# Three cross-attention stages: half of attend moved ahead of the next scores, queries moved behind the second transposes, two PSUM banks laid out anew

## The chip, the cores and the metric

The kernel runs on one core of one Trainium2 chip. The metric is the device time of one execution, in microseconds. Before the change it is 2495.28 us, the median of three runs (2491.23 to 2499.16).

## The reference

Four transformer layers work on `x` (64 batches of 128 rows, 128 wide). The first three are cross-attentions with 16 heads of 8 and with 77 keys from the context. What they compute, shortened to one batch:

```python
# layer 0 (stage A0): causal mask; no output projection
s = causal(q @ k.T / sqrt(8));  att = softmax(s) @ v
x = layernorm(att + x)
# layer 1 (stage A1): scores times given weights, given mask, output projection
s = where(mask, -inf, (q @ k.T / sqrt(8)) * weights)
x = layernorm(x + (softmax(s) @ v) @ Wo + bo)
# layer 2 (stage A2): mask by key, output projection
s = where(keymask == 0, -1e20, q @ k.T) / sqrt(128)
x = layernorm(x + (softmax(s) @ v) @ Wo + bo)
```

Feed-forward stages (F0, F2) follow layers 0 and 2. The fourth layer is self-attention with its own feed-forward stage (A3, F3). These have no part in the change.

## The kernel before

The program goes through the stages A0, F0, A1, A2, F2, A3, F3 in this order. In a cross-attention stage it takes the 64 batches one by one. Each engine has its own instruction stream, written out by hand: `step(b, has)` in `cross_tensor` (TensorE), `cross_scalar` (ScalarE), `cross_vector` (VectorE), `cross_gpsimd` (POOL, called GpSimd in the code) and `cross_sync` (the DMA queue, SP). `drive` calls `step` for every batch, with the first and last ones written out and the middle ones in a loop that is unrolled by four. Nothing schedules by itself: the order in `step` is the order on the engine, and semaphores hold the engines together. A name such as `pT_made` is an event, raised by the instruction that makes a value, and `pT_kept` the one that says it has been copied out of PSUM.

One step works on several batches at once, as in a pipeline. On TensorE, step b does:

- the scores of batch b+1 (`scores`, L648; in A0 on top of causal masks that it adds first, L630 and L645; in A2 with a key bias, L654), into PSUM banks 0 to 3;
- attend for b-1 (`attend`, L683): probabilities times values, 16 passes per half of the heads, four column groups side by side;
- in A1 and A2 the transpose of the normalised output of b-2 (`transpose_o`, L705) and its projection (`project_out`, L709);
- the transposes of the probabilities of b in two halves of eight heads (`transpose_p`, L666). Both halves use the banks 4 and 5, called `two`; so the second half waits until ScalarE's `keep_pT` (L754) has copied the first;
- the transposes that bring attend's result back to rows (`back`, L697);
- keys of b+2 (L620), values of b+1 (L623), queries of b+2 (`project_queries`, L616) and the transpose of x of b+3 (`transpose_x`, L612).

The banks 6 and 7 hold the small results. `att_bank` (7) has attend's output, the queries (`Q_COL`) and the transposed x (`X_COL`). `out_bank` (6) has the transposed output (`OT_COL`), its projection (`O_COL`) and what `back` writes (`BACK_COL`). Two engines don't use one bank at the same time, so several waits are there only because two values share a bank. For example `attend` waits until the transposed x has been copied, and `invert` on VectorE until the output projection is done.

ScalarE copies out of PSUM: attend's result (`keep_att`, L807), the transposed output (`keep_oT`, L813), both halves of the probabilities (L754), keys, values, queries (`keep_q`, L788 or L786) and x (`keep_xT`, L776). It also computes the exponentials (`exps`, L749). In A1 it builds the blocked keys in four instructions (`block_keys`, L769) and centres the layer norm (`centre`, L800).

VectorE takes the maxima and subtracts them (`peak` L853 and `shift` L858 in A0 and A2; in A1 `weigh` L866, `mask` L871, `peak_masked` L879). It normalises what `back` has made (`invert` L906, `normalise` L913), adds the residual (`sums` L925) and gathers the statistics (L929, L933). In A2 it prepares the key bias (`key_bias`, L896). POOL subtracts the maxima in A1 (`shift`, L992), and does the rest of the layer norm.

## Time and profile before

| what | value |
|---|---|
| median of three runs | 2495.28 us |
| profiled execution, its own time | 2491.23 us |
| span of the profile (first to last instruction) | 2489.5 us |
| TensorE matmuls busy | 2309.8 us, 93% of the span |
| VectorE busy | 1890.8 us, 76% |
| ScalarE busy | 1498.7 us, 60% |
| POOL busy | 1559.8 us, 63% |
| mean granted clock of TensorE | 0.982 of full speed |

The busy time is an average over seven stages with different limits. A0 lies before 385 us, A1 between 530 and 930 us, A2 between 935 and 1320 us of the span. TensorE's matmuls overlap one another in the profile: each begins while the one ahead is still passing through, so distances from start to start tell its pace, and a duration tells how long one result takes. In a row of the trace in order of time, the bracket at the end gives the idle time of the engine before it and what ended it.

### The profile page before, as it was taken

The page shows a single profiled execution, that of the slowest core. Times are in us where ns is not written, and L with a number is a line of the kernel's source. Part 1 is how long each engine was busy: PE and PEld are TensorE (multiplying, and loading weights), DVE is VectorE, ACT ScalarE, POOL GpSimd, SP SyncE. Part 2 cuts the span into 40 slices and gives each one's busy share as a digit, 9 for nine tenths or more (in the row PEclk, how much of TensorE's full clock was granted, in tenths as well). Part 3 has the DMA queues.
Part 4 walks back from the last instruction along what each step waited for, and adds up shares of the span by engine and source line. Part 5 has one row for each costly group of instructions (what it writes and reads, how often), then busy time and mean ns, then how long its engine had stood idle before and what let it go on. Part 6 is the DMA issues. An engine that isn't in the chain of part 4 may idle for free.

```text
span 2489.5 us, 83367 instructions
## 1 busy us (share of the span) xinstructions
PE 2309.8 (93%) x26926; PEld 1812.6 (73%) x26926; DVE 1890.8 (76%) x4003; ACT 1498.7 (60%) x3407; POOL 1559.8 (63%) x2438
## 2 busy tenths in 40 slices
PE   6999998978888888999998979999999999999899
PEld 4777777966666666777777867777777777777587
DVE  4777772169999985777775668888888888888566
ACT  4777775569898984888884524444444444444333
POOL 2666663139999992666666766666666666666332
PEclk9999999989999997999999989999999999999999
DMA  4111112245555541222221223333333333333111
GB/s 124 43 42 43 42 42 57 70 138 165 163 159 161 163 122 40 50 51 51 51 47 55 67 68 95 92 96 97 96 94 94 95 94 93 94 94 92 46 57 55
DMA packets 443043, 211.78 MB, mean 85 GB/s; under 512 B 206400, under 2 KB 433856, under 8 KB 442816
## 3 DMA queue, kind: packets, MB, share of 16 engines
q1 hardware_dynamic: 442944, 210.51, 31.9%
q8 instruction: 56, 0.92, 0.2%
q14 instruction: 43, 0.35, 0.1%
HBM read 113.36 MB, written 29.88 MB: 58 GB/s over the span
## 4 chain that ended last, share of the span: by engine, by line
PE 62%; POOL 15%; issue 7%; SPq 7%; ACT 3%; DVE 3%; DMA 1%; POOLq 1%; DVEq 0%; ACTq 0%
PE bank L666 10%; PE bank L1435 8%; PE bank L1395 8%; POOL sb_region L992 5%; PE bank L1132 5%; PE bank L683 5%; PE bank L648 4%; PE bank L1146 4%; PE bank L1463 4%; ACT sb_pT L754 3%; PE bank L1445 2%; PE bank L1421 2%; SPq L1337 2%; SPq L1340 2%; POOL sb_mean_shift L1013 2%
## 5 line engine op out<-in xcount | busy, mean ns | idle before, releaser
L666 PE MATMUL bank<-sb_ident,sb_region 128*77 128x128 f32 x3072 | 412.9, 278 | 57.1 <-ACT sb_pT L754 53.5
L754 ACT ACTIVATE sb_pT<-bank 77x1024 f32<-77x1024 f32 x384 | 391.6, 1020 | 81.5 <-PE bank L666 80.5
L666 PEld LDWEIGHTS bank<-sb_ident,sb_region 128*77 128x77 f32 x3072 | 348.0, 150 | 111.8 <-issue 107.8
L1525 ACT ACTIVATE sb_l<-sb_l 128x640 f32<-128x640 f32 x128 | 94.5, 738 | 386.2 <-DVE sb_l L1573 386.2
L853 DVE TENSOR_REDUCE sb_max<-bank 128x8 f32<-128x616 f32 x256 | 203.4, 795 | 149.2 <-PE bank L648 81.4
L749 ACT ACTIVATE sb_region<-sb_region 128x616 f32<-128x616 f32 x384 | 277.0, 722 | 25.4 <-POOL sb_region L992 25.4
L1646 POOL TENSOR_TENSOR sb_pn<-sb_l,sb_r_all 128x512 f32<-128x512 f32 x128 | 134.5, 1051 | 233.4 <-DVE sb_r_all L1583 228.3
L1395 PE MATMUL bank<-sb_region,sb_wqkv 128*128 128x128 f32 x2048 | 254.0, 278 | 1.0 <-ACT sb_region L1534 0.8
L1435 PE MATMUL bank<-sb_wvo,sb_region 128*64 128x512 f32 x1024 | 247.9, 605 | 0.0
L1395 PEld LDWEIGHTS bank<-sb_region,sb_wqkv 128*128 128x128 f32 x2048 | 242.5, 194 | 3.4 <-ACT sb_region L1534 1.3
L683 PEld LDWEIGHTS bank<-sb_pT,sb_v 77*32 77x32 f32 x6144 | 152.3, 109 | 92.7 <-issue 73.0
L683 PE MATMUL bank<-sb_pT,sb_v 77*32 77x128 f32 x6144 | 216.2, 277 | 3.8 <-ACT sb_pT L754 3.6
L858 DVE TENSOR_TENSOR sb_region<-bank,sb_max 128x616 f32<-128x616 f32 x256 | 204.7, 800 | 11.7
L1637 POOL TENSOR_TENSOR sb_region<-sb_region 128x512 f32<-128x512 f32 x128 | 162.5, 1270 | 77.5 <-PE bank L1421 63.3
L648 PE MATMUL bank<-sb_region,sb_qT 32*128 32x308 f32 x1536 | 157.4, 479 | 34.7 <-ACT sb_region L769 21.0
L1463 PEld LDWEIGHTS bank<-sb_region,sb_pT 128*64 128x64 f32 x2048 | 121.7, 137 | 78.0 <-issue 68.3
L1181 ACT ACTIVATE sb_fh<-bank,sb_L_xattn_ffb 128x256 f32<-128x256 f32 x256 | 109.4, 472 | 113.4 <-PE bank L1132 113.4
L1002 POOL TENSOR_TENSOR sb_var<-sb_mv,sb_ln_eps 128x1 f32<-128x1 f32 x192 | 68.0, 354 | 172.2 <-DVE sb_mv L933 172.2
L1561 DVE TENSOR_TENSOR sb_region<-bank,sb_cosT 128x512 f32<-128x512 f32 x256 | 172.8, 675 | 4.0 <-PE bank L1395 4.0
L1509 ACT ACTIVATE sb_region<-bank 128x512 f32<-128x512 f32 x256 | 151.1, 592 | 40.6 <-PE bank L1435 31.4
L1561 DVE TENSOR_TENSOR sb_region<-bank,sb_sinT 128x512 f32<-128x512 f32 x256 | 174.3, 681 | 0.0
L992 POOL TENSOR_TENSOR sb_region<-sb_region,sb_max 128x616 f32<-128x616 f32 x128 | 158.9, 1241 | 22.3 <-DVE sb_max L879 22.3
(183 smaller groups left out, 5632.9 us busy)
## 6 DMA issues: line engine op xcount, KB each, us to landing
sb_region<-in_side SPq DMA_DIRECT2D x64, 616.0 KB, 3.8
sb_pT<-sb_region SPq DMA_DIRECT2D x512, 64.0 KB, 2.1
sb_kF<-sb_region SPq DMA_DIRECT2D x512, 64.0 KB, 2.1
scratch_after_A<-sb_y SPq DMA_DIRECT2D x256, 64.0 KB, 1.7
sb_fx<-scratch_after_A SPq DMA_DIRECT2D x96, 128.0 KB, 2.1
sb_mask<-in_mask SPq DMA_DIRECT2D x64, 154.0 KB, 2.3
sb_x<-scratch_after_F SPq DMA_DIRECT2D x128, 64.0 KB, 1.9
sb_ctx<-in_ctxT SPq DMA_DIRECT2D x192, 38.5 KB, 1.8
```

Source lines behind the costliest of these rows:

```text
L648: mm = nc.tensor.matmul(bank[c][:, 0:QC], qT_s[b.par][rows, :], kblk_s[b.par][rows, :], start=(ph != "A0"), stop=(ph != "A2"))
L666: mm = nc.tensor.transpose(two[0:C, h * T:(h + 1) * T], p_s[b.par][:, head * C:(head + 1) * C], ident[:])
L683: mm = nc.tensor.matmul(att_bank[32 * i:32 * i + 32, k * T:(k + 1) * T], v_s[b.par][:, first:first + 32], pT_s[k][:, h * T:(h + 1) * T], s ...
L749: nc.scalar.activation(half(p_s[b.par], k), half(p_s[b.par], k), ACT.Exp, scale=SCALE[ph]).then_inc(exp_made.sem(b), 1)
L754: nc.scalar.activation(pT_s[k][:], two[0:C, :], ACT.Copy).then_inc(pT_kept.sem(b), 1)
L853: nc.vector.tensor_reduce(dst, by_bank_and_head(scores_half(k)), AX.X, ALU.max).then_inc(max_made.sem(b), 1)
L858: nc.vector.tensor_tensor(by_bank_and_head(by_bank(half(p_s[b.par], k))), by_bank_and_head(scores_half(k)), spread_max(k), ALU.subtract).t ...
L992: nc.gpsimd.tensor_tensor(by_head(half(p_s[b.par], k)), by_head(half(p_s[b.par], k)), spread(max_s[:, 8 * k:8 * k + 8], C), ALU.subtract)\
L1395: mm = nc.tensor.matmul(rope_bank[eo][:, n * T:(n + 1) * T], wqkv[:, col:col + 128], xnT_s[b.lap], start=True, stop=True)
L1435: mm = nc.tensor.matmul(vo_banks[g][r * SEG:(r + 1) * SEG, :], xnT_s[b.lap][:, g * SEG:(g + 1) * SEG], wvo[:, (2 * h + r) * HC * D:(2 * h ...
L1463: nc.tensor.matmul(out3_bank[g * SEG:(g + 1) * SEG, 0:D], pT_s3[h][:, c * T + g * SEG:c * T + (g + 1) * SEG], vo_s[h][:, (g * HC + c) * D: ...
L1561: ins = nc.vector.tensor_tensor(part[what][eo].rearrange("p (n t) -> p n t", t=T), src, table[:].unsqueeze(1).to_broadcast([128, BLOCKS, T ...
```

## The change

The banks are laid out anew: `att_bank` holds attend's output and the output's transpose and projection, `out_bank` holds queries, transposed x and what `back` writes. The waits follow from that. The queries' projection now waits until the output of b-1 is normalised (`o_made`), `back` waits for the copy of x, `keep_att` on ScalarE for the output's transpose, and the first half of attend for the sum of the batch two before it. `invert` loses its wait for the projection.

Then four orders change. On TensorE the second half of the transposes stands ahead of queries and x, and the first half of attend for batch b is issued at the end of step b, where it was at the start of step b+1 (behind the scores). On ScalarE in A1, `centre` and the second `keep_pT` stand ahead of `keep_q` and `keep_xT`; in A0 and A2 the first `exps` stands ahead of them. On VectorE in A0 and A2, `invert`, `normalise` and `sums` stand between the two halves of the maxima, and the statistics move to the front of the next step. POOL and the DMA queue keep their order.

```diff
-        Q_COL, X_COL = 2 * T, 3 * T
-        OT_COL, O_COL, BACK_COL = 0, T, 2 * T
+        Q_COL, X_COL, BACK_COL = 0, T, 2 * T
+        OT_COL, O_COL = 2 * T, 3 * T
...
-            def attend(b, k, columns=None):
+            def attend(b, k):
...
-                    if columns:
-                        pe.wait_ge(xT_kept.sem(columns), xT_kept.count(ph, columns))
+                    if ph != "A0" and (b + -2).exists:
+                        pe.wait_ge(sum_made.sem(b + -2), sum_made.count(ph, b + -2))
...
-            def back(b):
+            def back(b, columns):
                 pe.wait_ge(att_kept.sem(b), att_kept.count(ph, b))
-                if (b + -1).exists:
-                    if ph == "A0":
-                        pe.wait_ge(o_made.sem(b + -1), o_made.count(ph, b + -1))
-                    else:
-                        pe.wait_ge(oT_kept.sem(b + -1), oT_kept.count(ph, b + -1))
+                if columns:
+                    pe.wait_ge(xT_kept.sem(columns), xT_kept.count(ph, columns))
...
-                    attend(b + -1, 0, b + 2 if has(2) else None)
                     attend(b + -1, 1)
...
+                if has(0):
+                    transpose_p(b, 1)
+
+                if has(-1):
+                    pe.wait_ge(o_made.sem(b + -1), o_made.count(ph, b + -1))
+                elif has(3) and not has(2):
                     out_banks_left(b + 3)
                 if has(2):
                     project_queries(b + 2)
                 if has(3):
                     transpose_x(b + 3)
-                if has(0):
-                    transpose_p(b, 1)
                 if has(2) and ph == "A0":
                     mask_early(b + 2, b + 1 if has(1) else None)
+                if has(0):
+                    attend(b, 0)
...
             def keep_att(b):
                 act.wait_ge(att_made.sem(b), att_made.count(ph, b, 1))
+                if ph != "A0" and (b + -1).exists:
+                    act.wait_ge(oT_made.sem(b + -1), oT_made.count(ph, b + -1))
...
+                if weighted:
+                    if has(-3):
+                        centre(b + -3)
+                    if has(0):
+                        keep_pT(b, 1)
+                else:
+                    if has(1):
+                        keep_v(b + 1)
+                        exps(b + 1, 0)
                 if has(2):
                     keep_q(b + 2, b + 3 if has(3) else None)
                 if has(3):
                     keep_xT(b + 3)
-                if has(-3) and weighted:
-                    centre(b + -3)
-                if has(1) and not weighted:
-                    exps(b + 1, 0)
-                if has(0):
+                if has(0) and not weighted:
                     keep_pT(b, 1)
...
             def invert(b):
-                if ph != "A0" and (b + -1).exists:
-                    dve.wait_ge(proj_made.sem(b + -1), proj_made.count(ph, b + -1))
...
+                if has(-3):
+                    statistics(b + -3)
                 if has(1):
                     peak(b + 1, 0)
...
                 if has(1):
                     shift(b + 1, 0)
-                    peak(b + 1, 1)
-                    shift(b + 1, 1)
                 if has(-1):
                     invert(b + -1)
                     normalise(b + -1)
                 if has(-2):
                     sums(b + -2)
+                if has(1):
+                    peak(b + 1, 1)
+                    shift(b + 1, 1)
                 if has(2) and ph == "A2":
                     key_bias(b + 2)
-                if has(-2):
-                    statistics(b + -2)
```

TensorE, one step of A0 in the steady part, before (L648 scores, L683 attend, L666 transposes of the probabilities, L697 back, L620 keys, L623 values, L616 queries, L612 x, L630 and L645 causal masks):

```order
L648 MATMUL bank<-sb_region,sb_qT 128x308 x4
L683 MATMUL bank<-sb_pT,sb_v 32x128 x16
L666 MATMUL bank<-sb_ident,sb_region 77x128 x8
L697 MATMUL bank<-sb_ident,sb_region 128x128 x2
L620 MATMUL bank<-sb_ctx,sb_L_xattn_wk 128x77
L623 MATMUL bank<-sb_L_xattn_wv,sb_ctx 77x128
L616 MATMUL bank<-sb_xT,sb_L_xattn_wq 128x128
L612 MATMUL bank<-sb_ident,sb_x 128x128
L666 MATMUL bank<-sb_ident,sb_region 77x128 x8
L630 MATMUL bank<-sb_causal,sb_identb 128x308 x2
L645 MATMUL bank<-sb_causal,sb_identb 128x308 x2
```

The same step now (attend is L682, back is L693):

```order
L648 MATMUL bank<-sb_region,sb_qT 128x308 x4
L682 MATMUL bank<-sb_pT,sb_v 32x128 x8
L666 MATMUL bank<-sb_ident,sb_region 77x128 x8
L693 MATMUL bank<-sb_ident,sb_region 128x128 x2
L620 MATMUL bank<-sb_ctx,sb_L_xattn_wk 128x77
L623 MATMUL bank<-sb_L_xattn_wv,sb_ctx 77x128
L666 MATMUL bank<-sb_ident,sb_region 77x128 x8
L616 MATMUL bank<-sb_xT,sb_L_xattn_wq 128x128
L612 MATMUL bank<-sb_ident,sb_x 128x128
L630 MATMUL bank<-sb_causal,sb_identb 128x308 x2
L682 MATMUL bank<-sb_pT,sb_v 32x128 x8
L645 MATMUL bank<-sb_causal,sb_identb 128x308 x2
```

Queries and x have moved behind the second eight transposes, and half of attend stands between the two pairs of masks.

ScalarE, one step of A1 in the steady part, before (L807 attend's result, L813 transposed output, L749 exponentials, L754 halves of the probabilities, L769 blocked keys, L788 queries, L776 x, L800 centre):

```order
L807 ACTIVATE sb_region<-bank 128x256
L813 ACTIVATE sb_oT<-bank 128x128
L749 ACTIVATE sb_region<-sb_region 128x616
L754 ACTIVATE sb_pT<-bank 77x1024
L769 ACTIVATE sb_region<-bank,sb_key_bias_rows,sb_rowmask 128x77 x4
L788 ACTIVATE sb_qT<-bank,sb_L_xattn_bq 128x128
L776 ACTIVATE sb_xT<-bank 128x128
L800 ACTIVATE sb_z<-sb_t,sb_mean_shift,sb_rstd 128x128
L754 ACTIVATE sb_pT<-bank 77x1024
L749 ACTIVATE sb_region<-sb_region 128x616
```

The same step now (L809 is attend's result, L815 the transposed output):

```order
L809 ACTIVATE sb_region<-bank 128x256
L815 ACTIVATE sb_oT<-bank 128x128
L749 ACTIVATE sb_region<-sb_region 128x616
L754 ACTIVATE sb_pT<-bank 77x1024
L769 ACTIVATE sb_region<-bank,sb_key_bias_rows,sb_rowmask 128x77 x4
L800 ACTIVATE sb_z<-sb_t,sb_mean_shift,sb_rstd 128x128
L754 ACTIVATE sb_pT<-bank 77x1024
L788 ACTIVATE sb_qT<-bank,sb_L_xattn_bq 128x128
L776 ACTIVATE sb_xT<-bank 128x128
L749 ACTIVATE sb_region<-sb_region 128x616
```

The eviction of the queries has gone from ahead of centre and the second half of the probabilities to behind both.

VectorE, one step of A2 in the steady part, before (L853 maxima, L933 and L929 statistics, L858 shift, L906 reciprocal, L913 normalise, L925 sum, L896 key bias):

```order
L853 TENSOR_REDUCE sb_max<-bank 128x8
L933 BN_AGGR sb_mv<-sb_stats 128x2
L858 TENSOR_TENSOR sb_region<-bank,sb_max 128x616
L853 TENSOR_REDUCE sb_max<-bank 128x8
L858 TENSOR_TENSOR sb_region<-bank,sb_max 128x616
L906 RECIPROCAL sb_rden<-bank 128x16
L913 TENSOR_TENSOR sb_o<-bank,sb_rden 128x128
L925 TENSOR_TENSOR sb_t<-bank,sb_xb 128x128
L896 TENSOR_SCALAR sb_keybias<-sb_keymask 128x77
L929 BN_STATS sb_stats<-sb_t 128x6
```

The same step now (the lines are L931, L858, L935, L863, L908, L915, L927 and L901):

```order
L931 BN_STATS sb_stats<-sb_t 128x6
L858 TENSOR_REDUCE sb_max<-bank 128x8
L935 BN_AGGR sb_mv<-sb_stats 128x2
L863 TENSOR_TENSOR sb_region<-bank,sb_max 128x616
L908 RECIPROCAL sb_rden<-bank 128x16
L915 TENSOR_TENSOR sb_o<-bank,sb_rden 128x128
L927 TENSOR_TENSOR sb_t<-bank,sb_xb 128x128
L858 TENSOR_REDUCE sb_max<-bank 128x8
L863 TENSOR_TENSOR sb_region<-bank,sb_max 128x616
L901 TENSOR_SCALAR sb_keybias<-sb_keymask 128x77
```

Reciprocal, normalise and sum now stand between the two halves of the maxima, and the statistics ahead of the first.

## Rows read from the trace of the kernel before

**Rows 1.** Stretches: us, PE, PEld, DVE, ACT, POOL busy (instructions), clock, DMA, GB/s.

```profile
100.00:370.00 270.00, 257.20 (x3350) 199.85 (x3351) 213.85 (x484) 208.96 (x435) 173.74 (x338) 1.00 0.16 42
560.00:900.00 340.00, 284.74 (x3652) 219.42 (x3644) 320.01 (x649) 306.29 (x701) 316.12 (x430) 1.00 0.55 163
1020.00:1290.00 270.00, 265.36 (x3596) 212.19 (x3595) 213.30 (x500) 220.86 (x500) 177.04 (x350) 1.00 0.22 51
```

**Rows 2.** In order of time, A0: start, duration, engine, line, instruction [idle before].

```profile
202.93 1.10 PE L666 MATMUL bank<-sb_ident,sb_region 128*77 128x128 f32 x8
...
204.06 1.02 ACT L754 ACTIVATE sb_pT<-bank 77x1024 f32<-77x1024 f32 x1 [0.53 <-PE bank L666]
...
204.48 0.39 PE L616 MATMUL bank<-sb_xT,sb_L_xattn_wq 128*128 128x128 f32 x2
...
204.71 0.27 PE L612 MATMUL bank<-sb_ident,sb_x 128*128 128x128 f32 x1
...
205.23 1.07 PE L666 MATMUL bank<-sb_ident,sb_region 128*77 128x128 f32 x8 [0.25 <-ACT sb_pT L754]
...
206.13 0.42 PE L630 MATMUL bank<-sb_causal,sb_identb 128*128 128x308 bf16 x2
...
206.40 0.42 PE L645 MATMUL bank<-sb_causal,sb_identb 128*128 128x308 bf16 x2
...
206.75 0.80 PE L648 MATMUL bank<-sb_region,sb_qT 32*128 32x308 f32 x8
...
207.48 1.08 PE L683 MATMUL bank<-sb_pT,sb_v 77*32 77x128 f32 x32
...
208.49 1.10 PE L666 MATMUL bank<-sb_ident,sb_region 128*77 128x128 f32 x8
```

**Rows 3.** In order of time, one step of A1 on ScalarE and TensorE.

```profile
750.01 0.33 PE L705 MATMUL bank<-sb_ident,sb_o 128*128 128x128 f32 x1
...
750.23 0.38 ACT L807 ACTIVATE sb_region<-bank 128x256 f32<-128x256 f32 x1 [0.24 <-PE bank L683]
750.51 0.27 ACT L813 ACTIVATE sb_oT<-bank 128x128 f32<-128x128 f32 x1
...
751.24 0.72 ACT L749 ACTIVATE sb_region<-sb_region 128x616 f32<-128x616 f32 x1 [0.46 <-POOL sb_region L992]
...
751.86 1.00 ACT L754 ACTIVATE sb_pT<-bank 77x1024 f32<-77x1024 f32 x1
...
752.77 1.31 ACT L769 ACTIVATE sb_region<-bank,sb_key_bias_rows,sb_rowmask 128x77 f32<-128x77 f32 x4
...
753.96 0.37 ACT L788 ACTIVATE sb_qT<-bank,sb_L_xattn_bq 128x128 f32<-128x128 f32 x1
...
754.37 0.50 ACT L800 ACTIVATE sb_z<-sb_t,sb_mean_shift,sb_rstd 128x128 f32<-128x128 f32 x1
...
754.55 0.80 PE L648 MATMUL bank<-sb_region,sb_qT 32*128 32x308 f32 x8 [0.47 <-ACT sb_region L769]
754.75 1.03 ACT L754 ACTIVATE sb_pT<-bank 77x1024 f32<-77x1024 f32 x1
```

**Rows 4.** In order of time, one step of A2 on TensorE and VectorE.

```profile
1151.58 0.80 PE L648 MATMUL bank<-sb_region,sb_qT 32*128 32x308 f32 x8
...
1152.56 0.80 DVE L853 TENSOR_REDUCE sb_max<-bank 128x8 f32<-128x616 f32 x1 [1.04 <-PE bank L654]
...
1154.22 0.79 DVE L853 TENSOR_REDUCE sb_max<-bank 128x8 f32<-128x616 f32 x1
...
1154.50 0.38 PE L697 MATMUL bank<-sb_ident,sb_region 128*128 128x128 f32 x2
...
1155.94 1.07 PE L666 MATMUL bank<-sb_ident,sb_region 128*77 128x128 f32 x8
...
1156.72 0.20 DVE L896 TENSOR_SCALAR sb_keybias<-sb_keymask 128x77 bf16<-128x77 int32 x1
...
1157.08 0.80 PE L648 MATMUL bank<-sb_region,sb_qT 32*128 32x308 f32 x8
```

31 lines of the change are left out of this document (14 added, 17 removed).

## The prediction, before the changed kernel ran

> **What bounds the kernel now.** I read the profile from the outside in: the busy time by stretch first, then what TensorE and ScalarE waited for, then one batch of each stage instruction by instruction. Only the three cross-attention stages A0, A1 and A2 run the changed code; the other stages are the same in both programs.
>
> The stretches of [rows 1] are the steady middles of A0, A1 and A2. The length of a step (one batch) follows from their instruction counts: ScalarE executes 9 instructions per batch in A0, 13 in A1, 10 in A2. So A0 takes 270 / (435/9) = 5.59 us a batch, A1 340 / (701/13) = 6.31 us, A2 270 / (500/10) = 5.40 us. In A0 and A2 TensorE is busy 95% and 98% of the time. In A1 it is POOL, 316 of 340 us (93%); VectorE has 94%, ScalarE 90% and TensorE only 84%. A share alone doesn't name the bound, since each stage is a ring: the engines hand a batch round, and the step is as long as the slowest closed loop.
>
> In A0 the loop is visible in [rows 2]. TensorE turns the probabilities of a batch in two halves of eight transposes (L666), and both halves use the same two PSUM banks, so the second must wait until ScalarE has copied the first out (L754, 1.02 us). First half at 202.93, copy from 204.06 to 205.08, second half at 205.23: 2.30 us from one to the other, and the profile puts an idle 0.25 us before the second down to that copy. Whatever TensorE does inside these 2.30 us is free up to the stall. The other part of the ring, from 205.23 to the next first half at 208.49, is 3.26 us of TensorE work back to back: second transposes, causal masks, scores, attend. The step shown is 2.30 + 3.26 = 5.56 us, the mean of the stage 5.59.
>
> In A1 ScalarE waits 0.46 us for POOL before the exponentials, and TensorE's scores wait 0.47 us for ScalarE [rows 3]. In A2 the next scores (1157.08) start 0.16 us after VectorE has ended the key bias (1156.92) and 0.24 us later than eight transposes at 0.11 us need after 1155.94 [rows 4]: TensorE's loop and VectorE's chain are about equally long.
>
> **The change, part by part.** No arithmetic is added or removed; it is all order, waits, and which PSUM bank holds what.
>
> *(a) Queries and x transpose go behind the second transposes.* They start at 204.48 and 204.71, inside the free 2.30 us, and take 0.23 + 0.11 = 0.34 us (0.11 is the spacing of 128-column passes, 0.90/8 between 205.23 and 206.13) [rows 2]. The copy that ends the stall doesn't come sooner by moving them: it starts when the first transposes end. So the 2.30 stays 2.30 with 0.34 more stall in it, and the 3.26 grows by 0.34. Cost: +0.34 us a batch in A0, as much in A2's TensorE loop.
>
> *(b) Attend is split.* Half of it (L683, 16 of 32 passes) moves from behind the scores to the end of the step before. Both places lie between second and next first transposes, so its work costs nothing. But TensorE now changes between full, row-split and column-split matmuls more often. What a change costs can be read as a gap. Attend is 32 passes in four columns of the array, 8 rounds of 0.11 us or 0.90, and from its start to the next transposes 1.01 us pass (207.48 to 208.49): 0.11 us too much. From masks to scores it is 0.35 us (206.40 to 206.75) against 0.27 from mask pair to mask pair: 0.08 [rows 2]. Again, transposes to scores in A2 is 1.14 against 0.90, 0.24, part of it the wait for the key bias [rows 4]. The change from full to column-split is nowhere in the trace. Bounds for each added change: 0 to 0.24; I take 0.10, the nearest rows. A0 gets two (masks to attend, attend to mask): +0.21. A2 gets two and loses the 0.24: about -0.03. A0: 0.34 + 0.21 = +0.55 a batch, bounds 0.34 and 0.34 + 2 x 0.24 = 0.82.
>
> The Trainium skill, in TensorEngine Tiling (Array Packing), Key Properties, says that changing the tiling mode drains TensorE, which speaks against splitting attend; the gaps of 0.08 and 0.11 us in [rows 2] agree with it. Without any such drain the forecast would be some 13 us lower, with it as in the text.
>
> *(c) VectorE's order in A0 and A2.* Invert, normalise and sum move from behind the second maximum and shift to before them; the statistics move to the front, where VectorE idles 1.04 us waiting for the scores [rows 4], so they cost nothing. The moved three must wait for the back transposes. In A2, with the scores' start as zero (1151.58), VectorE is free for its next instruction at 1154.22, i.e. 2.64. The back transposes end at 1154.50 + 0.38 = 3.30; half an attend earlier (0.44) that is 2.86, and 0.03 us until VectorE sees it (as ScalarE sees the end of transposes, 204.03, at 204.06 in [rows 2]): 2.89. That inserts 0.25 us of waiting, and all that follows moves: the key bias ended at 5.34 (1156.92), now 5.59, and with the 0.16 us to the next scores the step is 5.75 us. TensorE's own loop gives 5.40 + 0.34 - 0.03 = 5.71, nearly the same. I take +0.35 for A2, bounds +0.10 (switches free, their 0.24 gone, VectorE not binding) and +0.58 (0.34 + 2 x 0.24 - 0.24 on TensorE). In A0 the same three instructions and the same wait give about what they give in A2, which stays under TensorE's 6.14 us.
>
> *(d) ScalarE's order in A1.* Queries and x eviction now come after centre and after the second copy, since the queries are made later. The scores of the next batch need the queries' eviction, the copy of the attend result needs those scores and the attend behind them, and everything else of the batch stands behind that copy in ScalarE's queue. Walk round this loop with the spacings of [rows 3], zero at the scores. Attend starts at 0.73 [rows 2], its remaining four rounds and the gap take 0.57, so the o transpose starts at 1.30 and takes 0.33 us [rows 3]; the attend eviction, which now waits for it (same bank), starts 0.03 later at 1.66. The next start after it: oT eviction +0.28; exponentials +0.17 (0.27 long, less the 0.1 by which neighbours overlap); first copy +0.62; block keys +0.91; centre +1.19; second copy +0.38; queries +0.91, at 6.12. Their eviction takes 0.37 us, and scores started 0.22 us after its end (754.33 to 754.55): 6.71 us. Before, it stood ahead of centre and second copy, 1.29 us sooner, and the slack of the loop went into the wait for POOL. So A1: 6.71 - 6.31 = +0.40. The lower bound is 0 (POOL keeps the stage at its old length), the upper +0.86 (the 0.46 us of waiting for POOL comes back in full, at centre or the exponentials). The new wait ahead of the queries' projection (the batch before must be normalised) has x transpose, half an attend and the next scores queued behind it; the queries are projected at about 4.7 (first copy 2.77 to 3.77, then eight transposes) and evicted at 6.12, so up to 1.1 us of it is hidden. POOL's and SP's instructions keep their order, and loads run three batches ahead.
>
> *The sum.* 63 step intervals in each stage: A0 63 x 0.55 = 35 us, A1 63 x 0.40 = 25 us, A2 63 x 0.35 = 22 us, together 82. The profiled execution took 2491.23 us (span 2489.5 plus 1.7 around it), so 2573; it was the fastest of the three shown, 4 us under their median, so 2577 us against 2495.28, 3.3% slower. With all lower bounds 63 x 0.44 = 28 us (2523), with all upper ones 63 x 2.26 = 142 us (2637).
>
> **Rivals.**
> 1. *A1 doesn't grow.* POOL is 93% busy there and may remain the bound, if block keys and the copies are less tight on ScalarE than my walk has them. For it: POOL's share. Against: the walk is closed, and without any wait for POOL in it is already above 6.31. Then 35 + 22 = 57 us, 2552. Chance 0.12.
> 2. *Faster, through A1.* TensorE is idle 16% of the time there [rows 1], and in the new order half an attend fills the time before the scores. If ScalarE evicted the queries before TensorE came to the scores, the wait would go, and the stage would shrink to POOL's 93%: 7% of 404 us, 28 us, if A0 and A2 came out even, as they would if the copy between the halves ended 0.34 us sooner: 2467. It decides on one number: queries' eviction ended under 6.09 us after the scores (6.31 less 0.22). The walk says 6.49. Chance 0.09.
> 3. *No change.* The stalls only change place (the 0.34 moved is work that TensorE would otherwise have idled for elsewhere). For it: the total of TensorE's work is the same. Against: the 3.26 us part of the ring has no idle time to fill in [rows 2]. 2495. Chance 0.05.
> 4. *Much slower.* TensorE idles more: A1 would have it busy for 5.28 us (284.74 over 53.9 batches) of 6.71, 79%. If it fell from its 2.4 GHz level to 1.2 GHz there, 5.28 us of work a batch would be 10.6 us, and 63 x 3.9 = 245 us come on top: 2820. Against: 84% busy in A1 had a granted clock of 1.00 [rows 1]. Chance 0.02; another 0.04 for milder delays above 2628 us.
>
> The Trainium skill, in TensorE: Matmul & The Clock Gate, HAM oscillation, tells of kernels whose clock falls because TensorE idles between groups of matmuls; by that rule rival 4 would hold, and the trace speaks for the clock staying, since with idle time in every batch of A1 it was never below full in [rows 1].
>
> **How the numbers follow.** The forecast has 0.68: all three stages grow, 2545 to 2615 us, 2577 the likeliest. With 0.12, 0.09, 0.05 and 0.06 for the rivals that is 1. About 0.3%, 7.5 us, is what can be told from no change. Faster is rival 2, 0.09; same is rival 3, 0.05; slower is the rest, 0.86. The range 2515 to 2628 holds the forecast and rival 1 and leaves out 0.2.
>
> **What would show it.** Step (a): in A0 the stall ahead of the second transposes grows from about 0.3 to 0.7 us, the step is 6.1 us and TensorE's busy share falls to about 87%. (b): a gap of about 0.1 us on each side of the early half of attend. (c): in A2 VectorE waits about 0.3 us for the back transposes ahead of the reciprocal, and the step is near 5.8 us. (d): in A1 POOL's share falls to about 88%, the scores wait for the queries' eviction in nearly every batch, and the step is 6.7 us. I am wrong if the first-to-second distance in A0 is clearly under 2.3 us, or if TensorE no longer waits for the queries in A1.

## The result, and the profile after

The changed kernel takes 2589.22 us (median of four runs, 2586.65 to 2593.78) against 2493.26 us for the kernel before. The ratio is 1.0386 with a 95% interval of 1.0356 to 1.0418: 3.9% slower, 96 us. The span of the profiled execution is 2591.4 us against 2489.5.

The stretches of the three stages, in the steady part, as in [rows 1] (us, then busy time of TensorE's matmuls, its weight loads, VectorE, ScalarE and POOL with their instructions, granted clock, DMA share, GB/s):

```profile
100.00:370.00 270.00, 252.45 (x3004) 175.89 (x3002) 186.98 (x434) 192.60 (x392) 156.34 (x305) 1.00 0.15 39
600.00:900.00 300.00, 235.60 (x3016) 179.86 (x3016) 272.25 (x531) 246.66 (x573) 244.96 (x353) 1.00 0.51 151
1100.00:1330.00 230.00, 212.20 (x2801) 162.91 (x2801) 164.94 (x387) 170.88 (x387) 136.33 (x272) 1.00 0.21 47
```

ScalarE's counts give the steps as before: A0 270 / (392/9) = 6.20 us, A1 300 / (573/13) = 6.81, A2 230 / (387/10) = 5.94, against 5.59, 6.31 and 5.40. From the first to the last scores of a stage the trace has 397, 426 and 375 us against 360, 396 and 342: 38, 30 and 33 us, together 101. All the lost time is in the three stages. Note what TensorE's busy time does: in A0 it goes from 95% to 93% while the step grows by 11%, so the share hardly tells the pace. The rows that follow show why: the causal masks that start at 206.37 last until 206.79, past the start of attend at 206.72, so the 0.08 us lost between them is no idle time in the trace.

One step of A0 in order of time, to be held against [rows 2]:

```profile
202.83 1.10 PE L666 MATMUL bank<-sb_ident,sb_region 128*77 128x128 f32 x8
...
204.08 0.45 PE L620 MATMUL bank<-sb_ctx,sb_L_xattn_wk 128*128 128x77 f32 x2
...
204.36 0.39 PE L623 MATMUL bank<-sb_L_xattn_wv,sb_ctx 128*77 128x128 f32 x2
...
205.13 1.07 PE L666 MATMUL bank<-sb_ident,sb_region 128*77 128x128 f32 x8 [0.38 <-ACT sb_pT L754]
...
206.03 0.39 PE L616 MATMUL bank<-sb_xT,sb_L_xattn_wq 128*128 128x128 f32 x2
...
206.26 0.27 PE L612 MATMUL bank<-sb_ident,sb_x 128*128 128x128 f32 x1
...
206.37 0.42 PE L630 MATMUL bank<-sb_causal,sb_identb 128*128 128x308 bf16 x2
...
206.72 0.64 PE L682 MATMUL bank<-sb_pT,sb_v 77*32 77x128 f32 x16
...
207.30 0.43 PE L645 MATMUL bank<-sb_causal,sb_identb 128*128 128x308 bf16 x2
...
207.66 0.80 PE L648 MATMUL bank<-sb_region,sb_qT 32*128 32x308 f32 x8
...
208.40 0.65 PE L682 MATMUL bank<-sb_pT,sb_v 77*32 77x128 f32 x16
...
208.97 0.77 PE L666 MATMUL bank<-sb_ident,sb_region 128*77 128x128 f32 x5
```

From the first transposes (202.83) to the second (205.13) it is 2.30 us, as before, and the second still wait for the copy. TensorE is idle for 0.38 us of them, where it was 0.25: 0.34 us of work left this part, but keys and values (204.08, 204.36) come 1.25 and 1.53 us behind the first transposes, where it was 1.15 and 1.33. Queries and x (206.03, 206.26) now come behind them. From the second transposes to the next first ones it is 3.84 us, where it was 3.26: 0.34 for queries and x, and most of the rest at the early half of attend, 0.35 from mask pair to attend (0.08 over the 0.27 of before) and 0.58 from attend to the next masks (four rounds of 0.11 and 0.14).

One step of A1 on TensorE (L648) and ScalarE, against [rows 3]:

```profile
756.18 0.80 PE L648 MATMUL bank<-sb_region,sb_qT 32*128 32x308 f32 x8 [0.87 <-issue]
...
757.93 0.38 ACT L809 ACTIVATE sb_region<-bank 128x256 f32<-128x256 f32 x1 [1.21 <-PE bank L701]
...
758.98 1.01 ACT L754 ACTIVATE sb_pT<-bank 77x1024 f32<-77x1024 f32 x1
...
759.88 1.33 ACT L769 ACTIVATE sb_region<-bank,sb_key_bias_rows,sb_rowmask 128x77 f32<-128x77 f32 x4
...
761.09 0.51 ACT L800 ACTIVATE sb_z<-sb_t,sb_mean_shift,sb_rstd 128x128 f32<-128x128 f32 x1
...
761.47 1.03 ACT L754 ACTIVATE sb_pT<-bank 77x1024 f32<-77x1024 f32 x1
...
762.37 0.38 ACT L788 ACTIVATE sb_qT<-bank,sb_L_xattn_bq 128x128 f32<-128x128 f32 x1
...
762.95 0.80 PE L648 MATMUL bank<-sb_region,sb_qT 32*128 32x308 f32 x8 [0.83 <-issue]
```

Scores at 756.18, attend's eviction (L809) 1.75 us later, then without a rest the copies, block keys, centre (L800), the second copy and at last the queries (L788), which end at 762.75. The next scores start 0.20 us later. The step is 6.77 us, and each piece of it waits for the one ahead.

One step of A2, against [rows 4]:

```profile
1202.78 0.80 PE L648 MATMUL bank<-sb_region,sb_qT 32*128 32x308 f32 x8
...
1205.67 0.26 DVE L908 RECIPROCAL sb_rden<-bank 128x16 f32<-128x16 f32 x1 [0.29 <-PE bank L693]
...
1207.75 0.27 PE L612 MATMUL bank<-sb_ident,sb_x 128*128 128x128 f32 x1
1207.91 0.19 DVE L901 TENSOR_SCALAR sb_keybias<-sb_keymask 128x77 bf16<-128x77 int32 x1
...
1207.95 0.65 PE L682 MATMUL bank<-sb_pT,sb_v 77*32 77x128 f32 x16
...
1208.08 0.28 ACT L786 ACTIVATE sb_qT<-bank 128x128 f32<-128x128 f32 x1 [0.72 <-PE bank L612]
...
1208.64 0.80 PE L648 MATMUL bank<-sb_region,sb_qT 32*128 32x308 f32 x8
```

VectorE's reciprocal (L908) waits 0.29 us for the back transposes. But the key bias (L901) ends at 1208.10, 0.54 us ahead of the next scores, so it holds nothing. The scores follow 0.69 us behind the early half of attend, which has 0.44 us of rounds, and 0.28 us behind the end of the queries' eviction (L786).

### The profile page after: what moved, and what is told of

Read it like the earlier page. It is cut to its first block and busy times, and to the rows that moved or that the text cites. A ratio compares the mean times of both kernels' runs of the same rounds, so it can differ in the third digit from the quotient of the medians.

```text
span 2591.4 us, 83416 instructions
## 1 busy us (share of the span) xinstructions
PE 2355.9 (91%) x26926; PEld 1806.6 (70%) x26926; DVE 1894.2 (73%) x4003; ACT 1498.3 (58%) x3407; POOL 1539.6 (59%) x2438
## 5 line engine op out<-in xcount | busy, mean ns | idle before, releaser
L666 PE MATMUL bank<-sb_ident,sb_region 128*77 128x128 f32 x3072 | 413.8, 278 | 85.7 <-ACT sb_pT L754 84.8
L666 PEld LDWEIGHTS bank<-sb_ident,sb_region 128*77 128x77 f32 x3072 | 350.2, 151 | 139.9 <-issue 137.7
L754 ACT ACTIVATE sb_pT<-bank 77x1024 f32<-77x1024 f32 x384 | 391.6, 1020 | 67.1 <-PE bank L666 67.0
L858 DVE TENSOR_REDUCE sb_max<-bank 128x8 f32<-128x616 f32 x256 | 203.5, 795 | 205.8 <-PE bank L648 118.0
L749 ACT ACTIVATE sb_region<-sb_region 128x616 f32<-128x616 f32 x384 | 276.8, 721 | 1.4 <-POOL sb_region L995 1.4
L682 PE MATMUL bank<-sb_pT,sb_v 77*32 77x128 f32 x6144 | 248.2, 279 | 3.6 <-ACT sb_pT L754 3.2
L682 PEld LDWEIGHTS bank<-sb_pT,sb_v 77*32 77x32 f32 x6144 | 144.8, 109 | 119.4 <-issue 69.3
L863 DVE TENSOR_TENSOR sb_region<-bank,sb_max 128x616 f32<-128x616 f32 x256 | 204.7, 800 | 11.7
L648 PE MATMUL bank<-sb_region,sb_qT 32*128 32x308 f32 x1536 | 157.4, 479 | 60.1 <-issue 41.6
L1005 POOL TENSOR_TENSOR sb_var<-sb_mv,sb_ln_eps 128x1 f32<-128x1 f32 x192 | 37.0, 193 | 264.7 <-DVE sb_mv L935 264.7
```

The lines of the kernel that those rows point to most:

```text
L648: mm = nc.tensor.matmul(bank[c][:, 0:QC], qT_s[b.par][rows, :], kblk_s[b.par][rows, :], start=(ph != "A0"), stop=(ph != "A2"))
L666: mm = nc.tensor.transpose(two[0:C, h * T:(h + 1) * T], p_s[b.par][:, head * C:(head + 1) * C], ident[:])
L682: mm = nc.tensor.matmul(att_bank[32 * i:32 * i + 32, k * T:(k + 1) * T], v_s[b.par][:, first:first + 32], pT_s[k][:, h * T:(h + 1) * T], s ...
L749: nc.scalar.activation(half(p_s[b.par], k), half(p_s[b.par], k), ACT.Exp, scale=SCALE[ph]).then_inc(exp_made.sem(b), 1)
L754: nc.scalar.activation(pT_s[k][:], two[0:C, :], ACT.Copy).then_inc(pT_kept.sem(b), 1)
L858: nc.vector.tensor_reduce(dst, by_bank_and_head(scores_half(k)), AX.X, ALU.max).then_inc(max_made.sem(b), 1)
```

## The experiments

The length of a step in the table is the distance from the 21st to the 61st scores of the stage in the trace, divided by 40. Layout means the new banks with their waits. The kernel before was run again beside each set and had medians of 2491.39 to 2493.78 us, so differences between medians of two sets are good to some 2 us. Every kernel made from the changed one keeps the first exponentials of A0 and A2 ahead of the queries' eviction on ScalarE, layout only too; no run undoes that alone. VectorE's new order also has, in A0, the sum over the context (one instruction of 0.22 us a batch) at the front of the step; it moves with the rest in each run on VectorE's order.

| kernel | A0 | A1 | A2 | median us | ratio to before, interval |
|---|---|---|---|---|---|
| before | 5.59 | 6.33 | 5.41 | 2493.26 | |
| changed kernel | 6.21 | 6.78 | 5.93 | 2589.22 | 1.0386 (1.0356 to 1.0418) |
| queries first again | 5.95 | 7.41 | 5.65 | 2593.72 | 1.0409 (1.0391 to 1.0426) |
| attend whole again | 6.48 | 8.19 | 6.36 | 2711.27 | 1.088 (1.086 to 1.0899) |
| ScalarE's A1 order back | 6.21 | 6.55 | 5.93 | 2578.37 | 1.0339 (1.0315 to 1.0363) |
| queries first, ScalarE back | 5.95 | 6.41 | 5.65 | 2531.69 | 1.0165 (1.0148 to 1.0182) |
| these two, and attend whole | 5.94 | 6.33 | 5.99 | 2552.42 | 1.0236 (1.0217 to 1.0256) |
| these three, and VectorE back (layout only) | 6.60 | 6.33 | 6.21 | 2599.82 | 1.0424 (1.0408 to 1.044) |
| VectorE's order back | 6.45 | 6.77 | 6.07 | 2614.12 | 1.0486 (1.0467 to 1.0505) |
| before, with VectorE's new order | 5.94 | 6.33 | 6.34 | 2566.76 | 1.0293 (1.0277 to 1.0309) |

**Queries first again (q_first).** The ring theory in the expectations is that of the prediction: a step is as long as its slowest closed loop. The edit is TensorE's step of the changed kernel with the second transposes behind queries and x:

```diff
-                if has(0):
-                    transpose_p(b, 1)
                 if has(-1):
                     pe.wait_ge(o_made.sem(b + -1), o_made.count(ph, b + -1))
...
                     transpose_x(b + 3)
+                if has(0):
+                    transpose_p(b, 1)
```

> The changed kernel with one thing undone: queries and x transpose stand ahead of the second transposes again, in all three stages. Ring theory (each stage is as long as its slowest closed loop): the 0.34 us come back into the gap between the two halves, but the queries must now wait there for the normalised output (VectorE has it 3.2 to 3.5 us after the scores), so not all is won: A0 6.14 to about 5.92 us a step, A2 5.89 to about 5.6, A1 unchanged at 6.77, since there ScalarE's order holds the queries back anyway. Sum -0.22 x 63 - 0.3 x 63 = -33 us, about 2556 us. Rival (each edit has its own price, wherever it stands): -0.34 us in every step of every stage, -64 us, about 2525 us. Second rival (the switches of the array's tiling are the cost, not the queries): no change, 2589 us.

Measured: A0 and A2 as the ring theory had them, 5.95 and 5.65. A1 grew by 0.63 us instead of staying, and ate the gain: 2593.72 us against 2556 expected. First what its loads of the queries waited for in A1 (total us, count, longest us), then one step there in order of time (L616 queries, L666 second transposes, L754 their copy on ScalarE):

```profile
PEld bank L616 <- DVE sb_o L915: 51.6, 40, 1.4
```

```profile
751.34 0.39 PE L623 MATMUL bank<-sb_L_xattn_wv,sb_ctx 128*77 128x128 f32 x2
...
752.88 0.30 PEld L616 LDWEIGHTS bank<-sb_xT,sb_L_xattn_wq 128*128 128x128 f32 x2 [1.39 <-DVE sb_o L915]
752.88 0.49 PE L616 MATMUL bank<-sb_xT,sb_L_xattn_wq 128*128 128x128 f32 x2 [1.16 <-DVE sb_o L915]
...
753.31 1.04 PE L666 MATMUL bank<-sb_ident,sb_region 128*77 128x128 f32 x8
...
754.39 1.02 ACT L754 ACTIVATE sb_pT<-bank 77x1024 f32<-77x1024 f32 x1 [0.62 <-PE bank L666]
```

In A1 VectorE normalises late, so the queries wait 1.16 us for it, and now the second transposes stand behind them, with ScalarE's second copy behind these. In the changed kernel nobody waits there: in the step of A1 shown above VectorE has the output at 760.37, and TensorE comes to the queries at 761.04, behind the second transposes. Putting the second transposes ahead of that wait is worth 0.63 us a step in A1, with ScalarE's order as it is. Both rivals fall by the stages: no stage gained 0.34 us, and the total, which is near that of no effect, is two gains and a loss.

**Attend whole again (attend_whole).**

```diff
                 if has(-1):
+                    attend(b + -1, 0)
                     attend(b + -1, 1)
...
-                if has(0):
-                    attend(b, 0)
```

> The changed kernel with attend whole again, both halves behind the scores. Rival first: splitting costs two more changes of tiling, gaps of 0.08 and 0.14 us in A0; if edits have their own prices, joining gives back 0.2 us a step in A0 and A2 and something in A1: -25 to -38 us, about 2557 us. Ring theory: the split also puts the back transposes and ScalarE's eviction of attend 0.44 us earlier behind the scores, and VectorE's and ScalarE's loops hang on that. Whole, A1's loop on ScalarE grows by 0.44 (6.77 to 7.2 us a step, +28 us), A2's VectorE chain (key bias ended 5.32 after the scores, now 5.76, and 0.2 to the next scores) gives 5.96 (+4 us), A0 about even (+0 to +4 us). Sum about +32 us, 2621 us.

Measured: +122 us, the right sign and four times the size. So the split is no loss within this layout; without it everything that hangs on the back transposes comes later. VectorE's waits ahead of the reciprocal in A0, two steps:

```profile
202.06 0.26 DVE L907 RECIPROCAL sb_rden<-bank 128x16 f32<-128x16 f32 x1 [0.51 <-PE bank L693]
...
208.50 0.26 DVE L907 RECIPROCAL sb_rden<-bank 128x16 f32<-128x16 f32 x1 [0.59 <-PE bank L693]
```

It waits 0.5 to 0.6 us there, where the changed kernel waits 0.16 us in about half the steps and not at all in the others, and the second maximum and the next scores come behind: 6.48 us, not the 6.2 expected. In A1 something else came on top. Three stretches of its trace (columns as above), and TensorE's scores in the first:

```profile
681.50:688.00 6.50, 4.39 (x48) 3.54 (x48) 5.44 (x12) 5.58 (x13) 5.02 (x7) 1.00 0.51 149
688.00:694.00 6.00, 4.23 (x60) 3.58 (x52) 5.77 (x11) 4.76 (x12) 4.29 (x8) 1.00 0.41 134
694.00:701.00 7.00, 6.71 (x57) 5.42 (x58) 3.63 (x8) 3.08 (x8) 3.54 (x6) 0.51 0.44 138
```

```profile
687.03 0.80 PE L648 MATMUL bank<-sb_region,sb_qT 32*128 32x308 f32 x8 [1.59 <-ACT sb_qT L787]
```

From 681.5 to 694 us the granted clock is full, 2.4 GHz; from 694 to 701 it is 0.51, nearly all at the level of 1.2 GHz. The loop had become so long that ahead of the fall TensorE waited for the queries' eviction in one piece of 1.59 us (up to 687.03), and then for 1.45 us (up to 694.28), in which the clock fell. In the kernel with queries first it was idle for as much of a step (busy 5.40 of 7.43 us, against 5.19 of 7.21 in a step at the full clock here), but in pieces of at most 1.16 and 0.96 us, and its clock stayed full. The Trainium skill, in TensorE: Matmul & The Clock Gate, HAM oscillation — how this bites in real kernels, tells of a clock that falls because TensorE idles between groups; this trace agrees in so far as its clock fell in the stage with these idle pieces, again and again, and that of the changed kernel, with pieces of at most 0.98 us, did not. That it was the length of one piece that decided is not shown. The steps of A1 that the fall leaves alone take 7.2 us, as the ring theory said, and the others 9.6. From first to last scores A1 has 507 us against 426; at 7.2 us a step it would have 454. So about 28 of the 81 us are the longer loop, and 53 came with the lower clock.

**ScalarE's A1 order back (a1_scalar_back).**

```diff
-                if weighted:
-                    if has(-3):
-                        centre(b + -3)
-                    if has(0):
-                        keep_pT(b, 1)
-                else:
+                if not weighted:
...
                     keep_xT(b + 3)
-                if has(0) and not weighted:
+                if has(-3) and weighted:
+                    centre(b + -3)
+                if has(0):
                     keep_pT(b, 1)
```

> The changed kernel with ScalarE's order in A1 as before: queries and x evicted ahead of centre and the second copy. TensorE's order stays as changed. Simple theory, as my prediction told it: the order on ScalarE is what lengthened A1, so A1 goes from 6.77 back to about 6.3 us a step, -30 us, 2560 us. Ring theory walked again with the changed TensorE order: the queries come only after the second transposes, so ScalarE waits for them, then evicts x, centres and copies the second half late, and the attend behind the next scores waits for that copy: 6.67 us a step, -6 us, about 2583 us. A0 and A2 unchanged by both.

Measured: A1 6.55, between the two, and 11 us from one kernel to the other, where the simple theory, that of my prediction, had 30 and the ring theory 6. ScalarE now waits for TensorE, which makes queries and x only behind the second transposes.

```profile
703.75 0.37 ACT L788 ACTIVATE sb_qT<-bank,sb_L_xattn_bq 128x128 f32<-128x128 f32 x1 [0.39 <-PE bank L612]
```

**Queries first and ScalarE back (q_first_scalar_back).** The edits of q_first and a1_scalar_back together, in short (that centre and the second copy leave their old place is not shown):

```diff
-                if has(0):
-                    transpose_p(b, 1)
...
                     transpose_x(b + 3)
+                if has(0):
+                    transpose_p(b, 1)
...
                     keep_xT(b + 3)
-                if has(0) and not weighted:
+                if has(-3) and weighted:
+                    centre(b + -3)
+                if has(0):
                     keep_pT(b, 1)
```

> Both undone: TensorE's queries ahead of the second transposes, and ScalarE's order in A1 as before. Ring theory: A0 and A2 as in the run with the queries alone (-33 us); in A1 the two orders only work together, and the loop falls to about 6.2 us so that POOL holds the stage again at 6.3: -30 us more. Sum about -63 us, 2526 us. Rival (prices add up): the gains of the two single runs added, whatever these are.

Measured: 2531.69 us against 2526 expected. In A1 the single edits gave +0.63 and -0.23 us a step, both together -0.37. Prices don't add; a loop is as long as its slowest way round.

**TensorE's order and ScalarE's A1 order back (tensor_scalar_back).** The kernel just above, with attend whole:

```diff
                 if has(-1):
+                    attend(b + -1, 0)
                     attend(b + -1, 1)
...
-                if has(0):
-                    attend(b, 0)
```

> The new bank layout and VectorE's new order, with TensorE's order as before (queries first, attend whole) and ScalarE's A1 order as before. It differs from the run with queries first and ScalarE back (A0 5.90, A1 6.39, A2 5.59 us a step, 2532 us) only in attend being whole. If the split is a cost, joining gives about 0.2 us a step in A0 and A2 back: 2507 us. Ring theory: the back transposes come 0.44 us later, and with them the normalised output, for which queries and (behind them) the second transposes wait, and VectorE's second maximum: A0 about 6.1, A2 about 5.9, A1 6.5 to 6.9 us. Sum +13 + 19 + 20 = about 2585 us. TensorE's clock stays full in A1 if its idle time stays in short pieces.

Measured: 2552.42 us, 20 us more than split, so the split pays here too; but only in A2 (0.34 us a step). A0 stayed even and A1 got 0.08 better, where I had expected 0.15 and more of loss: 33 us too pessimistic.

**VectorE's order back (vector_back).** The changed kernel with VectorE's `step` of the kernel before.

```diff
                 if has(1):
                     shift(b + 1, 0)
+                    peak(b + 1, 1)
+                    shift(b + 1, 1)
                 if has(-1):
                     invert(b + -1)
                     normalise(b + -1)
...
-                if has(1):
-                    peak(b + 1, 1)
-                    shift(b + 1, 1)
```

> The changed kernel with VectorE's order in A0 and A2 as before (both halves of the maxima, then invert, normalise, sum; statistics at the end). My prediction's step (c) says that the new order costs 0.25 us a step in A2 and nothing in A0: then the step of A2 falls from 5.89 to about 5.6 us, -18 us, 2571 us. Ring theory with the traces of the changed kernel: the queries now wait for the normalised output, which the old order makes 4.7 (A0) and 5.0 us (A2) after the scores, while TensorE comes to the queries at 4.5 and 4.75: +0.35 us a step in both, A0 about 6.5, A2 about 6.25, sum +45 us, about 2634 us. Under it the new VectorE order is what the new bank layout needs, not a cost.

Measured: +25 us, A0 6.45, A2 6.07: the sign of the ring theory and half of its 45 us. The new VectorE order is no cost in the changed kernel.

**Layout only (layout_only).** TensorE, ScalarE (but for the first exponentials in A0 and A2) and VectorE in the old order, the banks new. It is tensor_scalar_back with, on top, VectorE's step of the kernel before:

```diff
-                if has(-3):
-                    statistics(b + -3)
                 if has(1):
                     peak(b + 1, 0)
...
                     shift(b + 1, 0)
+                    peak(b + 1, 1)
+                    shift(b + 1, 1)
...
-                if has(1):
-                    peak(b + 1, 1)
-                    shift(b + 1, 1)
...
+                if has(-2):
+                    statistics(b + -2)
```

> The new bank layout with its waits, and all orders of the kernel before, but for ScalarE's first exponentials in A0 and A2. It differs from the run with TensorE and ScalarE back (A0 5.92, A1 6.29, A2 6.02 us a step, 2552 us) only in VectorE's order. The queries must wait for the normalised output, which the old VectorE order makes 4.7 (A0) and 5.0 us (A2) after the scores, while TensorE comes to them at 3.2; second transposes, masks and next scores queue behind. Ring theory: A0 4.86 + 0.33 + 0.91 + 0.62 = 6.7 us, A2 about 6.5 us, A1 unchanged: +50 + 30 = 2632 us. Rival (layout and waits are nearly free, VectorE's new order made the 59 us): 2493 to 2500 us.

Measured: 2599.82 us, 32 below what was expected, A0 6.60 and A2 6.21 us a step. TensorE's largest wait in A0, from the grouped waits (total us, count, longest us):

```profile
PE bank L616 <- DVE sb_o L911: 50.0, 41, 1.3
```

50.0 us in 41 steps: 1.2 us a step for the normalised output. The queries have to wait for it because what VectorE normalises from now lives in the queries' bank. The layout with the old orders is the dearest part, 107 us. It has the moved exponentials in it; the wait of 1.2 us in a step that grew by 1.0 us speaks for the banks.

**VectorE's new order alone (vector_only).** The kernel before, with:

```diff
+                if has(-3):
+                    statistics(b + -3)
                 if has(1):
                     peak(b + 1, 0)
...
                     shift(b + 1, 0)
-                    peak(b + 1, 1)
-                    shift(b + 1, 1)
...
                     sums(b + -2)
+                if has(1):
+                    peak(b + 1, 1)
+                    shift(b + 1, 1)
...
-                if has(-2):
-                    statistics(b + -2)
```

> The kernel before with nothing changed but VectorE's new order in A0 and A2. On the old layout invert waits for the projection of the batch two before and for the back transposes (3.05 us after the scores in A0, 3.5 in A2), and the second maximum and shift, for which the next scores wait, stand behind it. Ring theory: A0 about 6.1, A2 6.2 to 6.4 us a step, +33 and +55 us, 2581 us. Rival (orders on VectorE don't matter, since it idles 1 us a step): 2494 us.

Measured: 2566.76 us, 74 us more than before. VectorE's and TensorE's waits in A2 (total us, count, longest us):

```profile
DVE sb_rden L906 <- PE bank L709: 39.5, 44, 1.0
```

```profile
PE bank L648 <- DVE sb_keybias L896: 43.6, 45, 1.1
```

On the old layout the reciprocal waits 0.9 us a step for the output projection, and the key bias behind it holds the scores. That is A2. A0 has no projection, and there VectorE's chain closes through the masks:

```profile
202.63 0.26 DVE L906 RECIPROCAL sb_rden<-bank 128x16 f32<-128x16 f32 x1 [0.59 <-PE bank L697]
...
204.19 0.80 DVE L858 TENSOR_TENSOR sb_region<-bank,sb_max 128x616 f32<-128x616 f32 x1
...
205.04 0.43 PE L645 MATMUL bank<-sb_causal,sb_identb 128*128 128x308 bf16 x2
```

The reciprocal waits for the back transposes, the second subtraction of the maxima ends at 204.99, and only then can the second pair of masks overwrite the scores; their weight load waits for it in nearly every step of A0 (22.5 us in 45). A0 has 5.94 us a step with this order whether the layout is the old one or the new (tensor_scalar_back). So in A0 the new layout costs nothing once VectorE has its new order, and in A2 it saves 0.35 us a step of what that order costs. Neither half stands alone: layout 107 us, order 74 us, the two together 59.

**Towards a faster kernel.** These start from the kernel before. `bias_on_tensor` takes POOL's residual addition out of A1, adds the output bias by one more matmul, and leaves POOL an addition on 128x1 in its place; the residual's load moves behind the mask's load and waits for the sum two batches before:

```diff
+                mm = nc.tensor.matmul(out_bank[:, O_COL:O_COL + D], oT_s[b.par][:], w["wo"][:], start=True, stop=(ph != "A1"))
+                if ph == "A1":
+                    mm = nc.tensor.matmul(out_bank[:, O_COL:O_COL + D], ident[:], w["bo"][:], start=False, stop=True)
+                mm.then_inc(proj_made.sem(b), 1)
...
-                nc.vector.tensor_tensor(t_s[b.par][:], src, xb_s[b.par][:], ALU.add).then_inc(sum_made.sem(b), 1)
+                nc.vector.tensor_tensor(t_s[b.par][:], src, (xr_s if ph == "A1" else xb_s)[b.par][:], ALU.add).then_inc(sum_made.sem(b), 1)
...
                     if has(-3):
                         rstd(b + -3)
                         wait_earlier(pool, z_made, ph, b + -3, 2)
-                    if has(-1):
-                        residual(b + -1)
+                        nc.gpsimd.tensor_tensor(spare[:], ln_eps[:, 0:1], ln_eps[:, 0:1], ALU.add)
```

> The kernel before, with one thing taken off POOL in A1: the output bias is added on TensorE by a matmul with the identity behind the output projection, VectorE's sum reads the loaded residual directly, and POOL's residual addition (0.45 us a batch) is replaced by an addition on 128x1 (about 0.2 us with its wait). A0 and A2 keep theirs. It asks what holds A1 at 6.31 us a step before the change. If POOL (93% busy) together with VectorE's masks, which never run beside POOL's operations without one of them being lengthened, is the bound: 0.25 to 0.45 us a step less, 6.31 to about 6.0, -18 us, 2474 us. If the loop over scores, ScalarE and VectorE is as long by itself, as VectorE's 94% suggests: at most -4 us, 2488 us.

Measured: 2485.71 us, ratio 0.9966 (0.9956 to 0.9977), 0.3% faster than the kernel before; A1 6.20 us a step. The gain is 0.13, not 0.3 us. A stretch of A1, columns as above:

```profile
600.00:900.00 300.00, 267.77 (x3381) 208.46 (x3380) 292.84 (x582) 276.08 (x629) 242.06 (x389) 1.00 0.55 165
```

POOL is down to 81%, VectorE up to 98%, so VectorE is likely what holds the stage next; no run takes work off it. `key_bias_early` moves the key bias to the front of VectorE's step in A2:

```diff
             def step(b, has):
+                if has(2) and ph == "A2":
+                    key_bias(b + 2)
                 if has(1):
                     peak(b + 1, 0)
...
-                if has(2) and ph == "A2":
-                    key_bias(b + 2)
```

> The kernel before, with VectorE's key bias in A2 moved from behind the sum to the front of the next step, where VectorE waits for the scores. The scores waited for it: they started 0.16 us after its end. If that wait held the step, A2 goes from its mean of 5.42 us to TensorE's own loop, 5.34 to 5.36, -4 us, 2488 us. If TensorE's loop over the two halves of the transposes holds it in all steps, no change (within 1 us).

Measured: 2582.27 us, ratio 1.0358 (1.0341 to 1.0374), and neither theory had it. VectorE in A2 (6.88 us a step there):

```profile
1152.70 0.20 DVE L896 TENSOR_SCALAR sb_keybias<-sb_keymask 128x77 bf16<-128x77 int32 x1 [2.65 <-DMA sb_keymask<-in_keymask]
```

Its mask's transfer is issued late in the step before, behind a wait of the DMA queue, and lands in the middle of this one. The step's idle time at its front was no time in which this input was there. `key_bias_sooner` puts it right behind the second shift instead:

```diff
                     shift(b + 1, 1)
+                if has(2) and ph == "A2":
+                    key_bias(b + 2)
                 if has(-1):
                     invert(b + -1)
...
-                if has(2) and ph == "A2":
-                    key_bias(b + 2)
```

> The kernel before with VectorE's key bias in A2 ahead of invert, normalise and sum, right behind the second shift. Its mask has landed by then, unlike at the front of the step, where the earlier try made VectorE wait 2.65 us a step for the mask's transfer. If the key bias held the scores in some steps, A2 goes from a mean of 5.42 to 5.35 us: -4 us, 2489 us. If not, 2493 us.

Measured: 2491.56 us, ratio 0.9992 (0.9983 to 1.0001), A2 5.41 as before: no change. So the key bias doesn't hold A2 before the change, and TensorE's loop is what is left, which my reading of 0.16 us in [rows 4] had left open. Both ideas together, with the bias edit of bias_on_tensor and the key bias behind the second shift (bias_and_key_bias):

```diff
+                if has(2) and ph == "A2":
+                    key_bias(b + 2)
...
-                if has(2) and ph == "A2":
-                    key_bias(b + 2)
```

> The bias on TensorE in A1 (ratio 0.9966 to before) and the key bias right behind the second shift in A2, together. They touch different stages, so their gains should add: -8 and -4 us, 2481 us. Rival: the key bias gives nothing, 2485 us.

Measured: 2482.79 us, ratio 0.9963 (0.9949 to 0.9976), not to be told from the bias alone.

## Why the prediction was right, and where it missed

2577 us were forecast, 2589.22 measured; the measured time is inside the range, and the effect 96 us where 82 were expected.

- *(a) Queries behind the second transposes.* The distance of 2.30 us between the halves stayed, and 0.34 us went over to the other part of the ring, both to the hundredth. As a cause it is smaller than as a term: undoing it alone gives back 0.26 us in A0 and 0.28 in A2, for then the queries wait for the normalised output (9.7 us in 35 steps of A0).
- *(b) The split.* In A0 its two gaps are 0.08 and 0.14 us, 0.22 where 0.21 was put. In A2 the term was mis-sized: 0.09 ahead of attend and 0.25 from attend to the scores, less the 0.24 that go away, is +0.10 and not -0.03. The Trainium skill says in TensorEngine Tiling (Array Packing), Key Properties, that changing the tiling mode drains TensorE; gaps of 0.08 to 0.14 us in this trace agree with it. But not all of the 0.25 us is of that kind. The queries' eviction ends 0.28 us ahead of the same scores, and in q_first, where the queries come earlier, the shortest step of A2 ends with:

```profile
1174.12 0.27 ACT L786 ACTIVATE sb_qT<-bank 128x128 f32<-128x128 f32 x1
...
1174.58 0.64 PE L682 MATMUL bank<-sb_pT,sb_v 77*32 77x128 f32 x16
...
1175.16 0.80 PE L648 MATMUL bank<-sb_region,sb_qT 32*128 32x308 f32 x8
```

The eviction has ended 0.77 us ahead, and from attend to the scores it is 0.58 us, a gap of 0.14. So in such a step about 0.1 us of the 0.25 was most likely a wait for the queries' eviction, which stood in none of the terms: (a) makes the queries late, and the walk of A2 had only TensorE's own work. And the step's meaning was wrong: as a trade within this layout the split gains, 20 us with the other orders of before.
- *(c) VectorE.* The wait ahead of the reciprocal was put at 0.25 us and is 0.29. What failed is the step from it to the length of A2: the key bias no longer held the scores, TensorE's loop with the queries' eviction in it did. 5.40 + 0.34 + 0.10 = 5.84; of four steps in a row two take 5.87 and 5.89 us and the others 5.95 and 6.06, why is open. A2 was put at +0.35 us and is +0.52; this is the largest miss, 11 of the 19 us between the forecast and the sum over the stages.
- *(d) ScalarE in A1.* 6.71 us forecast, 6.77 in the step shown. Attend's eviction comes 1.75 us behind the scores, 0.09 later than in the walk, and the way from there to the next scores is 0.03 shorter. (The first copy, by the walk's own spacings, is at 2.73 to 3.73 and not at 2.77 to 3.77; nothing hangs on it.) The walk was right, the naming of the cause too narrow: the order on ScalarE and the one on TensorE make the loop together, as the runs with one of them undone show.
- *What the sum left out.* The new layout has no term in A0 and A2, and VectorE's order none in A0. The runs have 0.35 us a step of A0 and 0.58 of A2 with layout and VectorE's order alone; the split then takes 0.34 off A2, and the queries' move adds 0.26 and 0.28. So the terms describe the new step well, and don't say what each edit did. That they come near the 0.62 us of A0 is the longest loop walked rightly, not causes priced rightly.
- *What would show it.* Step lengths, the gaps around the early half and VectorE's wait came as named. Three signs didn't. The stall ahead of the second transposes in A0 grew from 0.25 to 0.38 us, not to 0.7. TensorE's share there fell to 93%, not 87%, since only these 0.38 us of a step of 6.14 are idle time in the trace, and the gaps count as busy. POOL's in A1 fell to 82% (245 of 300 us), not 88%, since it was busy for 5.54 us a step and not 5.86 any more. Its variance addition and its residual addition in a stretch of A1, in the kernel before (first two rows) and after:

```profile
L1002 POOL TENSOR_TENSOR sb_var<-sb_mv,sb_ln_eps 128x1 f32<-128x1 f32 x48 | 35.8, 746 | 0.0
L998 POOL TENSOR_TENSOR sb_xb<-sb_xr,sb_L_xattn_bo 128x128 f32<-128x128 f32 x48 | 21.8, 455 | 10.9 <-POOL sb_rstd L1004 9.9
```

```profile
L1001 POOL TENSOR_TENSOR sb_xb<-sb_xr,sb_L_xattn_bo 128x128 f32<-128x128 f32 x44 | 34.8, 791 | 10.1 <-POOL sb_rstd L1007 9.1
L1005 POOL TENSOR_TENSOR sb_var<-sb_mv,sb_ln_eps 128x1 f32<-128x1 f32 x44 | 8.4, 191 | 0.0
```

The variance addition went from 746 to 191 ns, and the residual addition from 455 to 791. In the 40 steps of the table the variance addition always ran beside VectorE's mask (`SCALAR_TENSOR_TENSOR`) where it took 746 ns, and never where it took 191. The residual addition always runs beside it now; before, it touched it in 19 of the 40 steps and was not longer for it.
- *POOL as the bound of A1.* The prediction named it with 93%, though VectorE had 94%. Taking an addition off POOL (bias_on_tensor) gave 0.13 us a step.
- *The rivals.* None came. The fall of the clock did not happen in the changed kernel (granted clock 1.00 in A1), and did in a near neighbour.

So the slowdown has two layers. Layout and VectorE's order, which need each other, cost 59 us. On them the split gains 20, and the two moves of queries and second copy lose 58 (2531.69 to 2589.22).

## What to carry to other kernels

In a pipeline across engines, draw the closed loops of the steady step, take the durations from the trace, and compare the longest loop with the next longest; an edit is worth the change of the longest, and undoing it alone only the distance to the next. In a kernel like this one, two values in one PSUM bank are a wait between their users, so a new layout is a change of order and should be walked like one. Work moved out of a gap that waits for a copy lengthens the rest of that loop by its full length (0.34 us here), however idle the engine looks.

## What was new about the hardware

Passing between full, row-split and column-split matmuls cost 0.08 to 0.14 us of TensorE's time in A0, each way. TensorE's granted clock stayed at its full level in A1 of q_first, with idle pieces of at most 1.16 and 0.96 us in a step of 7.4 us. In A1 of attend_whole, with as large a part of the step idle but a piece of 1.59 us in it, it fell to 1.2 GHz for some 7 us again and again (0.84 on average over 300 us). POOL's addition on 128x1 took 746 ns beside VectorE's `SCALAR_TENSOR_TENSOR` and 191 ns otherwise.
